# Sorting graph edges by indirect DMA: every scatter of the walk with 128 lanes instead of 125

## What was changed

All scatters of L730 take 128 lanes of the index ring and of the record ring. Lanes 0 to 124 carry what they carried. For lanes 125 to 127, which DVE and ACT never write in the walk, `pos_ring` is filled once before the walk with row numbers SPARE + 128 x (place in the ring) + lane: rows of strip 0 that are not read back, a different one for each of the 16 places of the ring and each lane. The source words of these lanes are the zeros that `rec_ring` was set to. Two DVE instructions are new: `dump_f` (128x1) in the constants, and the fill of `pos_ring` (128x16) directly before `tables_ready`. DVE's and ACT's own writes into the rings stay at 125 partitions, and no wait or semaphore value changes. No instruction changes its place in any queue.

```diff
-    assert NT_D + 2 * ST <= LANE and NTB <= LANE
+    SPARE = LANE - P * (4 * ST + 1)
+    assert NT_D <= SPARE and NTB <= SPARE
...
+        dump_f = sb("dump_f", [P, 1])
...
                             pool.indirect_dma_start(
-                                rec, bass.IndirectOffsetOnAxis(ap=pos_ring[0:EP, h, j, k:k + 1], axis=0),
-                                rec_ring[0:EP, h, j, words], None).then_inc(scattered[h], 16)
+                                rec, bass.IndirectOffsetOnAxis(ap=pos_ring[:, h, j, k:k + 1], axis=0),
+                                rec_ring[:, h, j, words], None).then_inc(scattered[h], 16)
...
             V.tensor_scalar(node_id[:], col_f[:, 0:NB], float(P), pid_f[:], ALU.mult, ALU.add)
+            V.tensor_scalar(dump_f[:], pid_f[:], float(SPARE), None, ALU.add)
...
+            V.tensor_scalar(pos_ring[:].rearrange("p h j k -> p (h j k)"), col_f[:, 0:4 * ST], float(P), dump_f[:], ALU.mult, ALU.add)
             V.tensor_scalar(lower, col_f[0:EP, 0:EP], pid_f[0:EP], None, ALU.is_lt)
             v.drain().then_inc(tables_ready, 1)
```

## The program it belongs to

```python
h = jnp.maximum(_layernorm(x), 0.0)
x = x + _L0_gnn_ref(h, src, dst, W, b)                 # one GCN layer
h = jnp.maximum(_layernorm(x), 0.0)
x = x + _L1_gnn_ref(h, edge_index, edge_weight, ...)   # two SAGE layers: segment_sum(weight * x[src], dst) / deg
h = jnp.maximum(_layernorm(x), 0.0)
x = x + _L2_gnn_ref(h, ..., edge_index, edge_type)     # relations: segment sums of x[heads] + r[rels] over tails, and back
h = jnp.maximum(_layernorm(x), 0.0)
x = x + _L3_gnn_ref(h, edge_index, edge_attr, ...)     # five attention layers: softmax over the edges of each dst
return x
```

## Where the time went without the edit

| | us |
|---|---|
| median of 3 runs | 12249.88 |
| lowest and highest of them | 12240.82, 12254.65 |
| the profiled execution | 12227.68 |
| its span, first to last instruction | 12225.8 |
| busy: PE, PE weight load, DVE, ACT, POOL | 9047.0, 8247.2, 5055.2, 1107.0, 7470.3 |
| mean granted TensorE clock | 0.614 of full speed |

### Profiler output for the unedited kernel

How to read it: one execution, slowest core, us unless ns; L and a number is a source line. 1 busy time by engine, 2 the same in 40 slices (tenths; PEclk the granted TensorE clock), 3 DMA queues, 4 the chain that set the end, 5 groups by cost and what they waited for, 6 DMA issues and landing times.

```text
span 12225.8 us, 232557 instructions
## 1 busy us (share of the span) xinstructions
PE 9047.0 (74%) x69511; PEld 8247.2 (67%) x69512; DVE 5055.2 (41%) x16207; ACT 1107.0 (9%) x4214; POOL 7470.3 (61%) x7201
## 2 busy tenths in 40 slices
PE   6666666664988899888677777777877687767776
PEld 5555555553887788888676667666766676667766
DVE  8655555555454344111632253224522362226222
ACT  0000000000134530000000000000000000000000
POOL 0588888886777667000267745775477547754776
PEclk6555555555999999999555555555555555555555
DMA  1333333332234431656611152114311241115111
GB/s 60 59 63 66 64 64 63 65 63 61 87 126 143 162 119 51 222 210 229 228 50 52 52 184 72 53 52 137 113 52 52 93 158 52 52 48 208 52 52 53
DMA packets 515912, 1175.32 MB, mean 96 GB/s; under 512 B 162488, under 2 KB 290659, under 8 KB 498514
## 3 DMA queue, kind: packets, MB, share of 16 engines
q1 hardware_dynamic: 280486, 791.36, 20.3%
q0 software_dynamic: 230240, 372.03, 12.1%
q10 hardware_dynamic: 5056, 10.16, 0.2%
HBM read 1021.47 MB, written 149.77 MB: 96 GB/s over the span
## 4 chain that ended last, share of the span: by engine, by line
POOL 49%; issue 20%; PE 16%; DVE 7%; DMA 4%; DVEq 2%; ACT 1%; POOLq 0%; ACTq 0%; SPq 0%
POOL AGG L753 14%; POOL X L753 11%; POOL row_ring L753 10%; POOL rec_b L730 7%; POOL rec_dst L730 7%; PE ps L963 6%; PE ps L942 3%; PE ps L940 2%; DMA TA<-lo_d 1%; PE ps L946 1%; DMA rec_dst<-rec_ring,pos_ring 1%; DVE dw_ring L1713 1%; PE ps L948 1%; PE ps L888 1%; DVEq L1732 1%
## 5 line engine op out<-in xcount | busy, mean ns | idle before, releaser
L912 PEld LDWEIGHTS ps<-ones_f,dw_ring 128*128 128x128 f32 x8320 | 2239.3, 329 | 1335.8 <-issue 1335.7
L912 PE MATMUL ps<-ones_f,dw_ring 128*128 128x1 f32 x8320 | 1828.6, 289 | 1208.6 <-DMA X<-table,idx_ring 480.9
L1328 DVE TENSOR_SCALAR dw_ring<-col_f,t_lo,t_alpha 128x128 f32<-128x128 f32 x4160 | 1138.2, 370 | 3672.8 <-PE ps L914 3670.6
L753 POOL DMA_INDIRECT row_ring<-table,idx_ring x1040 | 1001.8, 963 | 2310.9 <-DMA table<-TA 1300.8
L753 POOL DMA_INDIRECT X<-table,idx_ring x1560 | 1517.1, 973 | 475.5 <-issue 475.5
L753 POOL DMA_INDIRECT AGG<-table,idx_ring x1560 | 1506.8, 966 | 475.5 <-issue 475.2
L730 POOL DMA_INDIRECT rec_b<-rec_ring,pos_ring x800 | 1017.1, 1271 | 566.6 <-DVE pos_ring L1256 323.1
L833 PE MATMUL ps<-row_ring,dw_ring 125*128 125x150 f32 x1600 | 683.1, 529 | 875.2 <-ACT bkt_seen L614 859.3
L914 PE MATMUL ps<-X,dw_ring 128*128 128x128 f32 x3120 | 1208.0, 491 | 0.0
L914 PE MATMUL ps<-AGG,dw_ring 128*128 128x128 f32 x3120 | 1206.7, 491 | 0.0
L730 POOL DMA_INDIRECT rec_dst<-rec_ring,pos_ring x800 | 996.6, 1246 | 243.9 <-issue 235.9
(11 more groups left out here) (422 smaller groups left out, 15291.9 us busy)
## 6 DMA issues: line engine op xcount, KB each, us to landing
REC<-adj SPq DMA_DIRECT2D x125, 1600.0 KB, 6.2
TB<-lo_d SPq DMA_DIRECT2D x265, 512.0 KB
TA<-lo_d SPq DMA_DIRECT2D x260, 512.0 KB
adj<-REC SPq DMA_DIRECT2D x125, 960.0 KB
TA<-rows_f SPq DMA_DIRECT2D x200, 500.0 KB, 5.0
TA<-rows_h SPq DMA_DIRECT2D x200, 250.0 KB, 5.4
AGG<-table,idx_ring POOLq DMA_INDIRECT x1560
X<-table,idx_ring POOLq DMA_INDIRECT x1560
```

The costliest lines, as they stand in the source:

```text
L753: pool.indirect_dma_start(rows_in[place][:, j, :], None, tab, bass.IndirectOffsetOnAxis(ap=idx_ring[:, place, j:j + 1], axis=0)).then_inc( ...
L912: nc.tensor.matmul(psf[:, bass.ds(blocks[j] + W_SUM, 1)], dw_ring[:, u % 2, j, :], ones_f[:, 0:1], start=False, stop=False, skip_group_che ...
L1328: last = V.tensor_scalar(dw_ring[:, u % 2, j, :], col_f[:, 0:P], t_lo[:, tl], t_alpha[:, tl], ALU.is_equal, ALU.mult)
```

## On the chip

Faster: a run takes 2.2% less time than it did.

The changed kernel takes 11978.72 us (median of 4 runs, 11973.23 to 11990.86) beside 12252.26 us of the kernel before (4 runs, 12240.82 to 12259.31): 0.9779 of it, 95% interval 0.9762 to 0.9796, or 273.5 us less. Forecast were 332 us less and 11,918 us, with a range of 11,780 to 12,045.

A forecast was written before the change was run, and what follows sets the result against it. POOL's back-to-back scatters were taken to bound the walk. Saving 354 us of base less 22 us of excess gives 332 us, from 12,249.9 to 11,918 us; range 11,780 to 12,045.

The forecast's parts named there:

- What bounds the walk: In the walk, POOL goes from scatter to scatter with only its own 0.30 us gap; DVE, ACT and PE wait for landings.
- Part 1, the base: Walk's 1600 scatters: with 128 lanes each takes 0.96 us instead of 1.18, saving 354 us.
- Part 2, the excess: Walk scatters held until two-input DVE instructions end: time above the median grows from 123 to 145 us, 22 us lost.
- the factor of 1.17: Scatters start every 1.26 us instead of 1.48, so a 1.17 times larger share falls into DVE's holding stretch.
- The gap of POOL: Between scatters of the walk, POOL's idle time was to stay at 0.30 us each.
- rival B: In the walk, landings held behind row loads become the bound; POOL waits, walk 2300 us, kernel 12,049 us; chance 0.03.
- Parts 3 to 7: Landing cover, row loads, extra bytes, two new DVE instructions and stages after the walk: nothing, at most 0.5 us for the instructions.
- part 3: Beside POOL in the walk, waits of DVE, ACT and PE shrink but stay; a landing has 10.1 us of cover.
- part 4: SP's row loads in the walk come 1.15 times as often, DMA engines 40% busy instead of 35%: no cost.
- A: In the walk, DVE's instructions catch a scatter in every group; 231 us saved, kernel 12,019 us; chance 0.08.
- C: DVE stretches each 128-lane scatter of the walk to a mean of 1.447 us; kernel slower, 12,551 us; chance 0.02.
- D: Scatter duration in the walk belongs to L730's data, not lanes; nothing gained, 12,250 to 12,295 us; chance 0.03.

## Afterwards

### Why the prediction was right, and where not

- **What bounds the walk**: right. POOL shortened and the walk followed; the others kept waiting for landings, DVE for 595.3 us (forecast "down to some 500 us but present"), ACT for 977.8.
- **Part 1, the base**: 0.96 us, taken from L736, measured 0.959 for both tables; 354 us forecast, 356 measured. The reason (shares of a transfer) was put to the test with seven numbers of lanes and agrees with the packet records.
- **Part 2, the excess**: forecast 145 us, measured 154. The mechanism (a hold until the end of a two-input instruction) is shown by the kernels with an operand in PSUM. That the size came out near is luck: the hits of over 0.4 us, which the factor of 1.17 was meant for, fell from 85 to 64 (88 to 63 us), and scatters 0.1 to 0.4 us over the median rose from 127 to 353 (21 to 75 us), most of them behind L1236, which the prediction did not name.
- **The gap of POOL**: this is the step that failed. The prediction took the 0.30 us of every gap over unchanged and named as proof "gaps still 0.30 us". 14 gaps were 1.7 to 7.0 us long, together 57 us that no term held. They make up most of the 63 us by which the walk's gain fell short (332 to 268.6). They are not rival B as it was put: POOL waited neither for pos_ring nor for rec_ring in them, and both were there. But it waited for a landing, and behind a row load that landing was late, as B had it.
- **Parts 3 to 7**: part 3 had a landing needed only after the eight scatters of the next group; at the 14 places POOL needed the one of the scatter two before. With it part 4, which priced the row loads at nothing, missed some 37 of the 57 us (what goes beyond 14 gaps of 1.7 us). The rest was covered as said. The walk began at 392.9 instead of 391.95 us, the clock stayed at 0.50 and the later stages kept their lengths within some 15 us.
- **Rivals**: A did not come; 64 scatters of 1600 were over 0.4 us above the median, not one in each of the 200 groups. C and D are excluded by the median of 959 ns and the mean of 1055 (1688.8 / 1600).

**What stays open** is what makes POOL wait at these counts. Shown: the stalls need neither the place in the program nor 128 lanes as such; they come at a fixed count of scatters; their length is the wait for one landing, of the scatter two before (or three, with 128 and 125 lanes in turn), and then a fixed time (1.80 to 1.85 us in all 98 stalls of the seven kernels with 120 or 128 lanes throughout, 1.16 us with 128 and 125 in turn). The kernel before gave no warning: it has no such gap in its walk, and none in up to 767 gathers of L753 back to back. A store of entries, one a row of a share and one for the completion, fits the first stalls: 113 x 9 = 1017 entries for 128 and 120 lanes, 58 x 17.5 = 1015 for 128 and 125 in turn; 127 lanes, with 8 x 128 = 1024, stall every 8. But the same count would make 112 lanes stall before scatter 127, 96 before 145 and 125 before 39, and they never do. If there is a wait in them for a landing some scatters further back, it would leave no mark; no run here shows whether there is.

### What to carry to other kernels

An indirect DMA from POOL should have a number of lanes that splits evenly over the 16 engines: three idle lanes that write zeros took 356 us off 1600 scatters (273.5 us off the kernel), while a scatter of 127 lanes takes 2.54 us beside 0.96 us with 128. Where POOL writes descriptors all the time, look which DVE instructions beside it have two inputs in SBUF; a constant one in an idle PSUM bank takes the hold away at no cost to DVE (0.67 us before and after for the lane numbers). And when a stage that was smooth is made faster, its constant gaps are a term of the sum with a range of their own.

### What the hardware showed that I had not expected

The DMA queue of POOL moved fewer bytes with more lanes. Between 1000 and 2000 us, before:

```profile
q0 software_dynamic: 20544, 2.67, 7.0%
```

and after:

```profile
q0 software_dynamic: 22816, 2.24, 2.2%
```

(packets, MB, share of the 16 engines). Over the whole program it fell from 372.03 to 370.38 MB, 1.65 less. Three more lanes of 16 and 32 bytes add 800 x 3 x 48 = 0.12 MB. The difference of 1.77 MB is the filler: 11 packets of 25 x 4 bytes in each of 1600 scatters are 1.76 MB. The packet records show them, 7062 packets of 100 bytes beside 643 scatters between 1000 and 2000 us before, and none after. The other surprise is the stalls of POOL above.
